# Stacked rows by one transfer per head group and block, x sent earlier, and its statistics ahead of the routing

### What does this kernel compute?

```python
def _L0_xattn_ref(Q, K, V, mask, W_q, b_q, W_k, b_k, W_v, b_v, W_o, b_o):
    q = _split_heads(Q @ W_q.T + b_q)
    k = _split_heads(K @ W_k.T + b_k)
    v = _split_heads(V @ W_v.T + b_v)
    scores = jnp.einsum('bhqd,bhkd->bhqk', q, k) * scale
    scores = jnp.where(mask == 0, -jnp.inf, scores)
    attn = jax.nn.softmax(scores, axis=-1)
    out = jnp.einsum('bhqk,bhkd->bhqd', attn, v)
    ...
    return out @ W_o.T + b_o

def _L0_ffn_ref(x, weight, aux_weight1, aux_weight2, bias):
    h = jnp.einsum('btc,cd->btd', x, weight)
    h = jnp.einsum('btc,cd->btd', h, aux_weight1)
    h = jnp.einsum('btc,cd->btd', h, aux_weight2)
    return jnp.tanh(h + bias)

x = x + _L0_xattn_ref(_layernorm(x, axis=-1), ctx_1024, ctx_1024, mask, ...)   # Q, K, V
x = x + _L0_ffn_ref(_layernorm(x, axis=-1), ...)
```

### What was edited?

The columns of the query and key weights and their biases are reordered on the host (`by_row`), so that a head group's 128 partitions run over the column of the head first and over its 4 heads second. One DMA of 128 x 512 elements then fills the 32 rows of a block for 4 heads; before, it took one DMA for each of the 4 heads. There are 12 transfers for the queries and 12 for the keys, where there were 24 and 24, and each head group has its own semaphore and its own start. All are issued on SyncE's queue; GpSimd issued those of three query groups before. The first score matmuls may start after 12 passes instead of 27 (`ALONE`). x is sent ahead of the second weight chunk, and VectorE takes its statistics ahead of the routing. On ScalarE the high parts of `wq` come after the first two `raw_p12`, and those of `wv` and `w3` are spread between the queries; `high_k` comes ahead of `high_p12`, and `low_k` ahead of `low_p12` on VectorE. The three small operations on `n_b` move behind the last `low_q`, and the last of them has another form.

```diff
@@ -168,7 +168,7 @@
         ks_rows, qs_rows, ones_set, mask_rows = sems("ks_rows qs_rows ones_set mask_rows")
-        q_stacked, k_stacked = sems("q_stacked0 q_stacked1"), sems("k_stacked0 k_stacked1")
+        q_stacked, k_stacked = sems("q_stacked0 q_stacked1 q_stacked2 q_stacked3"), sems("k_stacked0 k_stacked1 k_stacked2 k_stacked3")
         nat_ps, nat_done, mT_h, m_rows = sems("nat_ps nat_done mT_h m_rows")
@@ -184,7 +184,7 @@
         ALL_PASSES = V_PASSES + KC * BANK_PASSES
-        ALONE = 27
+        ALONE = 12
         BEHIND = 2
@@ -271,21 +271,22 @@
-        STACKED = (slice(0, 1), slice(1, HG))
-
-        def stack(eng, dst, parts, sources, done, groups_):
+        def stack(eng, dst, parts, sources, m, done):
             for block_, part in enumerate(parts):
-                for g in range(4):
-                    eng.dma_start(dst[block_ * DK:(block_ + 1) * DK, :, :].bitcast(F32).rearrange("r (m g) n -> r m g n", g=4)[:, groups_, g, :],
-                                  sources[part][g * DK:(g + 1) * DK, groups_, :].bitcast(F32)).then_inc(done, 16)
+                eng.dma_start(dst[block_ * DK:(block_ + 1) * DK, 4 * m:4 * m + 4, :].bitcast(F32),
+                              sources[part][:, m, :].bitcast(F32)).then_inc(done, 16)
...
         def _(sp):
-            def stack_k(k, part):
-                sp.wait_ge(k_l, k * HG + STACKED[part].stop)
-                stack(sp, ks, K_PARTS, (a_hi, a_lo) if k else (kst_hi, kst_lo), k_stacked[part], STACKED[part])
+            def stack_q(m):
+                sp.wait_ge(q_l, m + 1)
+                stack(sp, qs, Q_PARTS, (qst_hi, qst_lo), m, q_stacked[m])
+
+            def stack_k(k, m):
+                sp.wait_ge(k_l, k * HG + m + 1)
+                stack(sp, ks, K_PARTS, (a_hi, a_lo) if k else (kst_hi, kst_lo), m, k_stacked[m])
@@ -301,13 +302,12 @@
             for kc in range(KC):
-                if kc == 2:
-                    sp.dma_start(x_sb[:, :, :], x.rearrange("(t p) d -> p t d", p=P)).then_inc(x_in, 16)
                 sp.dma_start(w1_raw[:, kc, :], w1[:, kc, :]).then_inc(w12_in[kc], 16)
...
                     sp.dma_start(const[:, :], const_in).then_inc(const_ld, 16)
+                    sp.dma_start(x_sb[:, :, :], x.rearrange("(t p) d -> p t d", p=P)).then_inc(x_in, 16)
             sp.dma_start(ident[:, :], ident_in).then_inc(ident_ld, 16)
@@ -322,15 +322,16 @@
             mask_in_rows(0)
-            sp.wait_ge(q_l, 1)
-            stack(sp, qs, Q_PARTS, (qst_hi, qst_lo), q_stacked[0], STACKED[0])
+            for m in range(HG - 1):
+                stack_q(m)
             sp.wait_ge(ctxT_ps, GT)
...
                          ones[0:1, :].bitcast(F32).unsqueeze(1).to_broadcast([1, H * QT, P])).then_inc(qs_rows, 16)
-            for part in range(2):
-                stack_k(0, part)
-            for part in range(2):
-                sp.wait_ge(k_stacked[part], 16 * 12)
+            stack_q(HG - 1)
+            for m in range(HG):
+                stack_k(0, m)
+            for m in range(HG):
+                sp.wait_ge(k_stacked[m], 16 * 3)
             sp.dma_start(x_late[:, :, :], x.rearrange("(t p) d -> p t d", p=P)).then_inc(x_again, 16)
@@ -346,8 +347,8 @@
                     mask_in_rows(k)
-                    for part in range(2):
-                        stack_k(k, part)
+                    for m in range(HG):
+                        stack_k(k, m)
                     for hg in range(HG):
@@ -555,9 +556,9 @@
                     pe.wait_ge(ks_rows, 16)
-                if what == "nat" and n < 2 and p == 0:
-                    pe.wait_ge(q_stacked[n], 16 * 12)
-                    pe.wait_ge(k_stacked[n], 16 * 12)
+                if what == "nat" and p == 0:
+                    pe.wait_ge(q_stacked[n], 16 * 3)
+                    pe.wait_ge(k_stacked[n], 16 * 3)
                 if what == "scores" and n == 0:
@@ -606,8 +607,8 @@
                     pe.wait_ge(v_done, (k + 1) * GT)
-                    for part in range(2):
-                        pe.wait_ge(k_stacked[part], 16 * 12 * (k + 1))
+                    for m in range(HG):
+                        pe.wait_ge(k_stacked[m], 16 * 3 * (k + 1))
                     pe.wait_ge(mask_rows, 16 * GT * (k + 1))
@@ -696,9 +697,6 @@
                     high(w2_hi[:, kc, :], w2_raw[:, kc, :], w2_h)
-            act.wait_ge(wq_in, 16)
-            for kc in range(KC):
-                high(wq_hi[:, kc, :], wq_raw[:, kc, :], wq_h)
             def raw_p12(m):
@@ -713,6 +711,9 @@
             raw_p12(1)
+            act.wait_ge(wq_in, 16)
+            for kc in range(KC):
+                high(wq_hi[:, kc, :], wq_raw[:, kc, :], wq_h)
             for t in range(QT):
@@ -723,22 +724,26 @@
             high_q(0)
+            act.wait_ge(wv_in, 16)
+            for kc in range(2):
+                high(wv_hi[:, kc, :], wv_raw[:, kc, :], wv_h)
             high_q(1)
...
             high_ctx(1)
+            for kc in range(2, KC):
+                high(wv_hi[:, kc, :], wv_raw[:, kc, :], wv_h)
             high_q(2)
...
             high_ctx(3)
+            act.wait_ge(w3_in, 16)
+            for kc in range(2):
+                high(w3_hi[:, kc, :], w3_raw[:, kc, :], w3_h)
             high_q(3)
-            act.wait_ge(wv_in, 16)
-            for kc in range(KC):
-                high(wv_hi[:, kc, :], wv_raw[:, kc, :], wv_h)
-            act.wait_ge(w3_in, 16)
-            for kc in range(KC):
+            for kc in range(2, KC):
                 high(w3_hi[:, kc, :], w3_raw[:, kc, :], w3_h)
             for m in range(HG):
+                high_k(0, m)
                 high_p12(m)
-                high_k(0, m)
             for j in range(GT):
@@ -852,9 +857,6 @@
             low(w3_lo, w3_raw, w3_hi, w3_h, w3_l)
-            pool.wait_ge(q_l, HG)
-            pool.wait_ge(ctxT_ps, GT)
-            stack(G, qs, Q_PARTS, (qst_hi, qst_lo), q_stacked[1], STACKED[1])
             low_chunk(wf_lo, wf_raw, wf_hi, wf_h, wf_l, 0)
@@ -1018,6 +1020,10 @@
             V.tensor_scalar(act_t[:, 0:1], act_t[:, 1:2], -1.0, 1.0, ALU.mult, ALU.add).then_inc(act_ready, 1)
+            dve.wait_ge(x_in, 16)
+            for t in range(QT):
+                last = V.bn_stats(stat[:, t, :], x_sb[:, t, :])
+            link(last)
             low_w1(1)
@@ -1030,21 +1036,17 @@
             V.tensor_scalar(place[:, :], const[0:NT, C_SLOT:C_SLOT + NT], rank[:, 0:1], None, ALU.is_equal).then_inc(place_ready, 1)
-            dve.wait_ge(x_in, 16)
-            for t in range(QT):
-                if t == 2:
-                    low_w1(2)
-                last = V.bn_stats(stat[:, t, :], x_sb[:, t, :])
-            link(last)
+            low_w1(2)
             for t in range(QT):
                 V.bn_aggr(mv[:, t, :], stat[:, t, :]).then_inc(moments, 1)
-            low_w1(3)
-
-            dve.wait_ge(route_ps, 1)
-            V.tensor_scalar(rows_i[:, :], ps[:, 6, 0:NT], const[:, C_P:C_P + 1], None, ALU.add).then_inc(rows_ready, 1)
-            V.tensor_copy(mrow[:, :], ps[0:NT, 7, 0:P]).then_inc(rows_ready, 1)
             dve.wait_ge(moments, QT)
-            inverse_deviation(0, QT)
+
+            def route():
+                dve.wait_ge(route_ps, 1)
+                V.tensor_scalar(rows_i[:, :], ps[:, 6, 0:NT], const[:, C_P:C_P + 1], None, ALU.add).then_inc(rows_ready, 1)
+                V.tensor_copy(mrow[:, :], ps[0:NT, 7, 0:P]).then_inc(rows_ready, 1)
+
+            inverse_deviation(0, QT, (None, route, lambda: low_w1(3)))
             for t in range(QT):
@@ -1052,9 +1054,6 @@
                 low_from_bank(xT_lo[:, :, cols], 4 + t, xT_hi[:, :, cols], P).then_inc(xT_l, 1)
-            link(V.tensor_scalar(n_b[:, 1:2], n_b[:, 0:1], 1.0, None, ALU.min))
-            link(V.reciprocal(n_b[:, 2:3], n_b[:, 1:2]))
-            link(V.tensor_tensor(n_b[:, 3:4], n_b[:, 1:2], n_b[:, 2:3], ALU.mult))
             dve.wait_ge(bqkv_in, 16)
@@ -1064,9 +1063,12 @@
             low_q(3)
+            link(V.tensor_scalar(n_b[:, 1:2], n_b[:, 0:1], 1.0, None, ALU.min))
+            link(V.reciprocal(n_b[:, 2:3], n_b[:, 1:2]))
+            link(V.tensor_scalar(n_b[:, 3:4], n_b[:, 1:2], n_b[:, 2:3], None, ALU.mult))
             for m in range(HG):
+                low_k(0, m)
                 low_p12(m)
-                low_k(0, m)
             for what, n, p in ORDER:
@@ -1184,10 +1186,14 @@
+    def by_row(a):
+
+        return a.reshape(*a.shape[:-1], HG, 4, DK).swapaxes(-1, -2).reshape(a.shape)
+
     get = {n: _np.asarray(a) for n, a in inputs.items()}
-    bias = [get["L0_xattn_b_q"].reshape(KC, P).T, get["L0_xattn_b_k"].reshape(KC, P).T, get["L0_xattn_b_v"].reshape(KC, P).T]
+    bias = [by_row(get["L0_xattn_b_q"]).reshape(KC, P).T, by_row(get["L0_xattn_b_k"]).reshape(KC, P).T, get["L0_xattn_b_v"].reshape(KC, P).T]
     shared = {
-        "wq": chunks(get["L0_xattn_W_q"].T), "wk": chunks(get["L0_xattn_W_k"].T), "wv": chunks(get["L0_xattn_W_v"].T),
```

(1 more changed line is left out.)

### What did one profiled run look like?

One profiled execution on the slowest core, in us unless ns is written; L12 is line 12 of the kernel. 1 busy time (PEld: TensorE's weight loads), 2 busy tenths in 40 slices (PEclk: granted clock), 3 DMA queues, 4 the chain that ended last, 5 costly groups with the idle time before them and its releaser, 6 DMA issues.

```text
span 173.9 us, 2070 instructions; the slowest of 8 cores (170.5 to 173.9 us)
## 1 busy us (share of the span) xinstructions
PE 151.1 (87%) x736; PEld 99.7 (57%) x736; DVE 117.7 (68%) x214; ACT 78.7 (45%) x121; POOL 87.9 (51%) x64
## 2 busy tenths in 40 slices
PE   0585998999999699906999999999999989999990
PEld 0453686788888478705785444253443225888890
DVE  0535988996095078802689765695689896699852
ACT  2122558455982111200227886475667981311340
POOL 1020679930999910110495599788877660000080
PEclk9999789999999999995799999999999999999999
DMA  4999999514314999982605100000000001000014
GB/s 123 151 325 297 320 324 348 179 26 102 65 42 110 235 207 272 221 181 41 209 0 185 64 0 2 0 4 0 4 0 6 0 0 64 9 4 0 0 65 176
DMA packets 8592, 18.95 MB, mean 109 GB/s; under 512 B 1586, under 2 KB 2498, under 8 KB 7938
## 3 DMA queue, kind: packets, MB, share of 16 engines
q1 hardware_dynamic: 7490, 15.37, 31.9%
q0 software_dynamic: 1088, 3.41, 7.4%
HBM read 11.24 MB, written 1.05 MB: 71 GB/s over the span
## 4 chain that ended last, share of the span: by engine, by line
PE 55%; DMA 9%; issue 8%; POOL 8%; DVE 7%; SPq 6%; ACT 5%; POOLq 0%
PE ps L395 10%; PE ps L544 9%; DMA w_raw<-in_w 7%; PE ps L424 6%; PE ps L414 5%; PE ps L512 5%; PE ps L378 4%; PE ps L380 4%; PE ps L379 4%; PE ps L432 4%; SPq L280 4%; DVE m_run L957 3%; POOL wq_lo L822 3%; DMA ks<-kst_lo 3%; POOL sums L839 3%
## 5 line engine op out<-in xcount | busy, mean ns | idle before, releaser
L957 DVE TENSOR_REDUCE m_run<-ps 128x1 f32<-128x512 f32 x64 | 44.0, 691 | 27.4 <-PE ps L395 26.7
L839 POOL TENSOR_TENSOR sums<-prob 128x2048 f32<-128x2048 f32 x7 | 32.1, 4582 | 10.4 <-ACT prob L683 10.4
L683 ACT ACTIVATE prob<-ps 128x1024 f32<-128x1024 f32 x32 | 31.2, 1023 | 12.9 <-PE ps L414 12.7
L395 PE MATMUL ps<-ks,qs 97*128 97x512 f32 x64 | 27.6, 435 | 8.0 <-issue 5.6
L395 PEld LDWEIGHTS ps<-ks,qs 97*128 97x128 f32 x64 | 12.3, 194 | 22.2 <-DVE m_run L957 10.8
L414 PE MATMUL ps<-qs,ks 99*128 99x512 f32 x64 | 20.2, 410 | 0.0
L424 PE MATMUL ps<-prob,vals 128*32 128x512 f32 x128 | 17.0, 604 | 0.0
L822 POOL TENSOR_TENSOR wf_lo<-wf_raw,wf_hi 128x512 fp32r<-128x512 f32 x4 | 5.1, 1285 | 22.6 <-ACT wf_hi L655 22.6
L883 POOL TENSOR_TENSOR y_out<-y_out,x 128x512 f32<-128x512 f32 x3 | 3.9, 1295 | 23.9 <-ACT y_out L798 23.9
L414 PEld LDWEIGHTS ps<-qs,ks 99*128 99x128 f32 x64 | 11.3, 189 | 6.6 <-ACT prob L683 3.2
L456 PE MATMUL ps<-w_hi 128*128 128x512 f32 x16 | 5.7, 490 | 9.1 <-ACT w_hi L655 9.1
(11 more groups left out here) (137 smaller groups left out, 343.1 us busy)
## 6 DMA issues: line engine op xcount, KB each, us to landing
w_raw<-in_w SPq DMA_DIRECT2D x8, 256.0 KB, 8.2
qs<-qst_hi POOLq DMA_DIRECT2D x8, 192.0 KB, 6.7
ks<-kst_hi SPq DMA_DIRECT2D x8, 192.0 KB, 8.2
x_sb<-in_x SPq DMA_DIRECT2D x1, 1024.0 KB, 10.5
wq_raw<-in_wq SPq DMA_DIRECT2D x1, 1024.0 KB, 11.6
wk_raw<-in_wk SPq DMA_DIRECT2D x1, 1024.0 KB
wv_raw<-in_wv SPq DMA_DIRECT2D x1, 1024.0 KB
w_raw<-in_w SPq DMA_DIRECT2D x1, 1024.0 KB, 23.3
```

What stands on the lines that cost most here:

```text
L395: M.matmul(ps[:, 4 + turn % 2, :], qs[0:MASK_ROW + 1, h, qt * P:(qt + 1) * P], ks[0:MASK_ROW + 1, h, :], start=True, stop=True).then_inc(n ...
L683: A.activation(prob[:, u % 4, 2 * half:2 * half + 2, :], ps[:, 2 * half:2 * half + 2, :], ACT.Exp, scale=SCALE).then_inc(exp_done, 1)
L839: G.tensor_tensor(sums[:, pair % 2, :, :], prob[:, u % 4, :, :], prob[:, u % 4 + 1, :, :], ALU.add).then_inc(sum_done, 1)
L957: V.tensor_reduce(dst, ps[:, 4 + turn % 2, :], AX, ALU.max).then_inc(nat_done, 1)
```

### What were the times without the change?

| what | value |
|---|---|
| median of 3 runs | 177.44 us (175.14 to 178.87) |
| time of the profiled execution | 175.65 us |
| span of its slowest core | 173.9 us (the cores: 170.5 to 173.9) |
| granted TensorE clock, mean per core | 0.956 to 0.988 |
| busy: PE, DVE, POOL, ACT | 87%, 68%, 51%, 45% of the span |

### Did it help?

Slower: a run takes 5.2% more time than it did.

The kernel after took 185.98 us (median of 4 runs, 184.41 to 195.18) against 176.78 us for the kernel before in runs on the same chip: a ratio of 1.052, with a 95% interval of 1.041 to 1.063. It is 9.2 us slower, where 9 us of gain were forecast. Now and then an execution of either kernel runs slower because the cores of one die get a lower clock (the 195.18 us here, at 0.83 on two cores), and every ratio given here leaves such executions out. The profiled execution took 185.43 us; the span of its slowest core is 183.6 us (all cores: 178.7 to 183.6).

What follows compares the result with a forecast made beforehand. The prediction took the stacking by DMA, not TensorE, to bound the stage alternating product passes and first score matmuls. Sum: 177.4 - 10.0 (stops, slow stretch) + 0.5 (short waits) + 0.7 (front) = 168.6 us, between 165.0 and 172.8 us.

Steps and rivals of the forecast that it cites:

- bound by the stacking, not by TensorE: Stage alternating product passes and first score matmuls: stacking by DMA bounds it; TensorE stops 2.03 us, then 5.61 us.
- The bytes are the same: Stacking transfers: same bytes in half as many issues, queries moving during key products; last key group lands near 60.
- The end of both stops and of the slow stretch: TensorE's waits for stacked keys (2.0, 5.6 us) and lower-clock matmuls until 84.97 (2.4 us) all go: 10.0 us gained.
- 0.5 us for fewer passes ahead of the first score matmul: Alternating stage: about 0.5 us of the saving may return as short waits behind the passes, 12 instead of 27.
- 0.7 us lost in the front: Before the query product: wq's high parts (2.19 us) delay xT's; earlier statistics give part back; net loss about 0.7 us.
- Later stages move up unchanged: Stages behind the alternating passes and score matmuls: they start earlier and keep their lengths, with no term in the sum.
- The way to the other side that was named: Stacking: wider transfers drain no faster, keys end near 75, front loses 2 us or more: 178 us; slower by over 2%: 0.02.

### Why was the prediction wrong?

The forecast was 168.6 us; measured were 185.98 us, against 176.78 us for the kernel before in the same runs. The main cause is the form of the new transfers. Each reads 128 partitions and writes 32, and that moves 118 GB/s where the old form, 32 partitions into 32, moves 177 GB/s: twelve of the new ones by themselves took 26.7 us for 3.15 MB, twelve of the old 13.3 us for 2.36 MB. Without the start and the end of each batch it is 126 against 218 GB/s. It is the spread of the source: the old form with every fourth partition as its source took 19.5 instead of 13.3 us. Put alone into the kernel before, at the old start times and on the old two queues, the new transfers made it 7.4% slower (190.3 against 178.1 us), with TensorE stopped for 18.50 us where it had stopped for 5.61. With the old transfers put back into the changed kernel the ratio to before fell from 1.052 to 1.017. With 27 passes ahead of the first score matmul put back as well, and three waits taken out on VectorE, it was 0.996 (0.990 to 1.002).

**That the stage in which TensorE takes turns between product passes and first score matmuls is bound by the stacking, not by TensorE: right.** TensorE waited for stacked rows in every kernel that was tried, and each change of the transfers moved the stage.

**"The bytes are the same" and half as many issues carry them, so the last keys land near 60 us: this is the step that failed.** The issues did come early: the queries' from 34.84 us, the last keys' at 59.84. But the forecast kept the old rate for a transfer with another source, and counted issues and bytes where the shape of the transfer counts. The DMA engines were fully busy from 31 to 70 us at 162 and then 143 GB/s, and the last keys had landed at 83.06 us (85.6 us as the median of the cores, 78.8 before). With that backlog the first group's keys, which stand in one queue behind the queries of all four groups, came 9 us later than before (first score matmul at 70.0 against 61.2 us, medians of the cores).

**The end of both stops and of the slow stretch, 10.0 us: wrong in sign.** One stop of 13.79 us took their place on the slowest core, and the clock was at its lower level behind it again, with score matmuls and passes 0.43 us apart from 71.31 to 73.87. The stage grew by 3.9 us instead of losing 9.5. The 10.0 us were also read from one core: the second stop was 5.61 us on the slowest core of the kernel before, and 1.2 to 4.6 us on the other seven. With the old transfers put back into the changed kernel the second stop went away on all cores, and the first one stayed.

**0.5 us for fewer passes ahead of the first score matmul: mis-sized.** While TensorE stands at the wait of a score matmul it runs no pass, so every pass not yet issued is left for later. With 27 passes put back ahead of the first score matmul (ALONE) in the changed kernel, where it had 12, the stage took 40.1 instead of 43.3 us, and the kernel 181.55 instead of 185.98 us; the two were timed in different batches, so 3 to 6 us is what can be said (1.052 against 1.019 of before). The small number rested on the same mistake, that the rows would be there in time.

**0.7 us lost in the front: right in direction, mis-sized.** It was 2.6 us to the first value pass. The query product waits 2.26 us for xT_hi instead of 0.74 us, because the high parts of wq, 2.19 us, now stand between. The earlier statistics of x were to give part of that back and did not: the transposes of the normed x started at 24.8 us, against 23.3 us before (medians of the cores). With the old transfers and the 27 passes put back and three waits taken out on VectorE, the front was still 2.4 us late, so it belongs to x sent earlier and to the new orders on ScalarE and VectorE. Which of them costs how much was not tried.

**Later stages move up unchanged: wrong.** From the first matmuls whose scores go to the exponentials to the first residual it took 61.8 us instead of 59.3, since VectorE idled 3.3 to 4.0 us at the branch ahead of the residual instead of 1.24 us. Nothing in the change was meant for that place. The reordering put three more waits beside other waits, and they lengthen VectorE's program; three such waits added to the kernel before gave the same 3.5 to 3.9 us and a ratio of 1.017, and the three taken out of the changed kernel gave 1.24 us again.

**The way to the other side that was named, the wider transfers draining no faster and the keys ending near 75 us, for 178 us,** pointed at the right place, but had the wide form at the old rate. It is slower by a third over a batch, and by more in its middle.

The sum by stages, on the medians of the cores: 2.6 in the front, 3.9 in the alternating stage, 2.5 at the branch, less 0.9 behind it, 8.1 to 8.7 us (the spans' medians differ by 8.7), of the 9.2 us measured. The alternating stage hides a larger loss than it shows. With the old transfers, 27 passes and the three waits taken out, it took 36.1 us, 3.3 us less than before: ScalarE's new order lets GpSimd start the stacking of the last three query groups at 47.6 us instead of 54.6 (medians of the cores). The same stage took 40.1 us with the new transfers and 27 passes, and 43.3 us with the new transfers and 12 passes.

The whole change loses less than its transfers alone, 9 against 12 to 13 us. In it the queries of the last three groups go out 15 to 18 us earlier (from 37 to 46.5 us instead of 55.1 to 61.6). The kernel with all of the change but 27 passes differs from the one with the new transfers alone in these start times, in the single queue and in the orders on the engines, and its stage took 40.1 us instead of 52.2. That most of these 12 us belong to the earlier starts is likely, but the parts were not tried one by one.

### What carries over to other kernels?

Before merging transfers inside the on-chip memory, look at which partitions each side covers: here merging saved issues, which ended a first stop of 2 to 4 us where nothing else was changed, but it cost a third of the rate or more. A batch of the transfers by themselves measures that in one run. Read the size of a stop that is to be removed on all cores, not on the slowest alone. In a stage that alternates work of two kinds on one engine in a fixed order, keep the independent work ahead of the first wait until the profile shows that the awaited data has landed. And compare the idle time at branches after any reordering, since a few more waits can move it by microseconds.

### What was not expected of the hardware?

- Source and destination both count. In batches of 12 transfers into 32 partitions, a source of 32 adjacent partitions gave 177 to 185 GB/s, and one spread over 128 (all of them, or every fourth) 118 to 121 GB/s; 128 into 128 gave 317 GB/s, at least, since its 12 issues alone took 7 of its 9.9 us. The first step, 32 into 32 against 128 into 128, agrees with the port map of the Trainium skill ("SBUF — State Buffer", "Door 1: The DMA port swizzle"). Why the spread source is slower still stays open. In the changed kernel the wide form moved 143 GB/s, against 126 in the middle of its batch; there the blocks of destination rows change from one transfer to the next, in the batch only after four, and whether that is the reason was not tried.
- Two queues carried the new form at 126 GB/s and one at 118; for the old form it was 174 with two and 177 with one. The Trainium skill, "DMA: Bandwidth & Descriptors", section "Issuing engines are not separate DMA queues", says that transfers issued from several engines share the same 16 DMA engines, so that a second one saves issue time only; the batches agree.
- The jump over the skipped body cost VectorE 1.24 us, or 3.3 to 4.0 us with a program three waits longer ahead of it; the same on all eight cores. The Trainium skill, "Runtime: NRT & Kernel Launch", section "Instruction fetch mechanics", says that instructions are fetched in blocks, and that a jump to a target outside the blocks at hand waits for a fetch. The traces fit it: the profile's pages count 7 packets on one of the instruction queues in the three kernels with the short program (before, the new transfers alone, and the changed kernel with the old transfers and three waits taken out) and 8 in the four with the long one. That the target moved over the edge of a block was not seen directly.
